# Weighed sums in three visits, one in each third of a head, with one third more between the steps of the choice and on both sides of the mixing

## The chip, the cores and the metric

The kernel runs on one core of a Trainium2 chip. The core has five engines with instruction queues of their own: TensorE (PE in the profile, its weight loads PEld), VectorE (DVE), ScalarE (ACT), GpSimd (POOL) and SyncE (SP), which here issues most of the transfers. The metric is the device time of one execution in microseconds, the median of several runs; lower is better.

## The reference

Six residual steps on an input of 8 batches x 512 tokens x 128 channels:

```python
x = x + 0.5 * _L0_ffn_ref(_layernorm(x), ...)    # mixture of 8 experts, two per token, fixed capacity
x = x + _L0_attn_ref(_layernorm(x), ...)         # 16 heads, latent keys and values, causal softmax
x = x + 0.5 * _L0_ffn_ref(_layernorm(x), ...)    # the same experts again
x = x + 0.5 * _L1_ffn_ref(_layernorm(x), ...)    # mixing with the token before, sigmoid gate, squared relu
x = x + _L1_attn_ref(_layernorm(x), ...)         # 16 heads, masked in chunks of 64, softmax
x = x + 0.5 * _L1_ffn_ref(_layernorm(x), ...)    # the same mixing again
```

In the expert step a router of three layers gives 8 logits per token; the two largest are the choice. `pos`, a sum over all tokens before, gives each chosen token its slot in the expert's 80 slots per batch, and tokens past the capacity are dropped.

## The kernel before

**Heads and thirds.** Attention is the backbone of the program. There are 16 instances (8 batches in each of two attention layers) of 16 heads, 256 heads in all. Each head is cut into three thirds, b = 0, 1, 2, by query tiles: 512 columns, then 256 and 128, then 384. A pair (n, b) of head and third is a tick, and all engines walk the same list of ticks. In a tick PE computes the scores by query of head n + 8 (`by_query`, `ps<-krep,qrep` or so in the profile, with a mask matmul in some heads), from which VectorE takes row maxima (`maxima`, tile `qmax`, L1297 and L1299). Then it computes the scores by key of head n (`by_key`), which ScalarE turns into probabilities (`weights`, tile `prob`, L1051), and GpSimd zeroes the triangle on the diagonal (`hide`, L898, semaphore `cut`). Two PSUM banks serve each kind of scores, so PE can be at most two ticks ahead of VectorE and of ScalarE.

**Weighed sums.** Four heads make a unit u. `weigh(u, b)` multiplies values and probabilities of the third b of all four heads: groups of four matmuls of 9 stationary columns, each of the four writing another 32 partitions of one PSUM bank (PV). It waits for `cut` of the unit's last head, third b. In the kernel before, all three parts run one after another at the end of the third third of head 4u + 4. When the last part is through (`pv_mm`), ScalarE copies the bank (`pvs`, L1060 and L1063), PE transposes it in the middle third of the next head (L1614), and VectorE normalizes it into `y` in the last third of that head (L1307, L1310).

**The other steps** (router, choice, dispatch, experts, combine, mixing, projections, layer norms) are laid into the ticks by a planner. A group m of two batches goes through the expert step; `choice(m, s)`, `dispatch(m, s)` and so on are lists of steps with `NEXT` between them. `lay(first, last, steps)` puts such a list into the ticks of a section: a `NEXT` moves on by at least one tick, and a step also moves on while the tick's load (tables SHARE for PE and VECTOR_SHARE for VectorE) has reached a limit, which is the smallest with which the list fits into the section. So a `NEXT` that falls where the load has moved the place already changes nothing. Within a tick every engine does the attention work first, then the steps in the order of the list. Three PSUM rooms are given to the steps in turn.

In the choice VectorE finds the two experts (`find`), writes the one-hot tile `chosen` (`mark`, L1161) and the gates (`weights`), and PE sums `chosen` over the tokens before (`pos`, `ps<-chosen,before` and `ps<-chosen,ones_b`). In the mixing PE transposes the normed batch (`turn`, L1373), VectorE mixes it with the token before (`mix`, L1252 and L1254, into tiles that are called `dispt`, `rh` or `work` in the profile, whose space they borrow), and PE multiplies it by the key weights (`ck`, `wk_t`) and the gate weights (`cr`). `mixing` is used by `last_mixing`, for the eight batches of the second mixing; the first mixing of a batch has a list of its own (`mixings`).

Of the kernel before, what the change touches and what calls it, by code (L numbers as in the profile page):

```python
# [54 lines left out]
NB = len(BANKS)  # L55
# [11 lines left out]
def macaron(nc, x, dq, uq, dkv, uk, uv, wo0, rw1, rb1, rw2, rb2, rw3, rb3, ew1, eb1, ew2, eb2,  # L67
            wq, bq, wk, bk, wv, bv, wo, bo, att_scale, w_r, w_k, w_v, mu_r, mu_k, out):
    ctx = ExitStack()
    with ctx:  # L70
# [8 lines left out]
        def sem_ring(name, n):  # L79
            return [sem(f"{name}_{i}") for i in range(n)]  # L80
# [77 lines left out]
        def bank(b, lo=0, hi=BANK, p0=0, p1=P):  # L158
            return ps[p0:p1, b * BANK + lo:b * BANK + hi]
# [161 lines left out]
        WEIGH_AT = UNIT  # L321
# [5 lines left out]
        def starts(n, at):  # L327

            u = (n - at) // UNIT
            return u if (n - at) % UNIT == 0 and 0 <= u < UNITS else None  # L330
# [34 lines left out]
        NEXT = ("next",)  # L365
# [12 lines left out]
        def norm(d, l, i):  # L378
            return [("stats", d, l, i), NEXT, NEXT, ("apply", d, l, i), NEXT, NEXT, ("turn", d, l), NEXT]
# [3 lines left out]
                    + [NEXT, ("lg", m, s), NEXT, ("lgt", m, s), NEXT])  # L383

        def choice(m, s):
            return [("split", m, s), ("exp", m, s), ("find", m, s), NEXT, ("mark", m, s), NEXT, ("weights", m, s), ("pos", m, s), NEXT]

        def dispatch(m, s):
            return ([("matrix", m, s, 0), ("matrix", m, s, 1), NEXT, ("matrix", m, s, 2), ("matrix", m, s, 3), ("gsplit", m, s),
# [18 lines left out]

        def mixing(r, s, d):
            return (norm(d, ("mixing", *r, s), r[0] + s)  # L410
                    + [("mix", r, s), NEXT, ("ck", r, s), ("cr", r, s), NEXT, NEXT, ("cv", r, s), NEXT])

        def prepare(a):
            return norm(PAIR, ("attention", a), batch_of(a)) + [("q", a), ("v", a), ("k", a), ("rep", a, 0)]
# [239 lines left out]
        mix = sem_ring("mix", PAIR)  # L654
# [33 lines left out]
        def took(*step):  # L688

            return taken[nth[step][0]], nth[step][1] + 1  # L690
# [34 lines left out]
        if True:  # L725
            with nc.Block() as block:
# [631 lines left out]
                def _(pe):  # L1358
                    def mm(o, left, right, start=True, stop=True):
                        return pe.matmul(o, left, right, start=start, stop=stop, skip_group_check=True)  # L1360
# [193 lines left out]
                    def by_query(k, b):  # L1554

                        r, h = rep_of(k)
                        f = NB * k + b
                        if k % UNIT == 0 and b == 0:
                            pe.wait_ge(laid[r], 16 * LAY_DMAS * (k // UNIT // REP_RING + 1))
                        if f == NB * THIRD_FROM + 2:  # L1560
                            pe.wait_ge(taken[0], count[0])
                        elif f >= 2:
                            pe.wait_ge(sq_use, f - 1 if f < NB * THIRD_FROM + 2 else f - 2)
                        for qt, _, size, at in BANKS[b]:
                            ins = mm(bank(query_bank(k, b), at, at + size), qrep[0:ROWS_S, r, h, qt * P:(qt + 1) * P],
                                     krep[0:ROWS_S, r, h, 0:size], True, k not in PLAIN)
                            if k in PLAIN:
                                ins = mm(bank(query_bank(k, b), at + size - P, at + size), ident_b[:, :], mask[:, T - P:T], False, True)
                        ins.then_inc(sq_mm, 1)

                    def by_key(k, b):

                        r, h = rep_of(k)
                        f, u = NB * k + b, k // UNIT
                        if k % UNIT == 0 and b == 0:
                            pe.wait_ge(max_in[u % 2], 16 * (u // 2 + 1))
                        at_end = f - NB * FOURTH_FROM
                        if at_end in (2, 3):
                            pe.wait_ge(sq_use, NB * HEADS)
                        elif f >= 2:  # L1580
                            pe.wait_ge(ex, f - 1 if at_end < 2 else f - 3)
                        for _, kt, size, at in BANKS[b]:
                            ins = mm(bank(key_bank(k, b), at, at + size), krep[0:ROWS_E, r, h, kt * P:(kt + 1) * P],
                                     qrep[0:ROWS_E, r, h, T - size:T])
                        ins.then_inc(sk_mm, 1)

                    def weigh(u, b):

                        a, h = UNIT * u // NH, UNIT * u % NH
                        if b == 0 and u % (NH // UNIT) == 0:  # L1590
                            pe.wait_ge(*took("v", a))
                        pe.wait_ge(cut, NB * (UNIT * u + UNIT - 1) + b + 1)
                        if b == 0:
                            pe.wait_ge(mt_sb, min(u + 2, UNITS))
                            if u:
                                pe.wait_ge(y_sb, u)
                        for _, kt, size, at in BANKS[b]:
                            at += PROB_AT[b]
                            for j in range(UNIT):
                                ins = mm(bank(PV, T - size, T, 32 * j, 32 * j + HD + 1), vaug[a % 2][:, kt, h + j, :],  # L1600
                                         prob[:, (UNIT * u + j) % PRING, at:at + size], b == 0, b == NB - 1)
                        ins.then_inc(pv_mm, 1)

                    def max_rows(u):
                        pe.wait_ge(max_parts, u + 1)
                        if u >= 2:
                            pe.wait_ge(y_sb, u - 1)
                        pe.transpose(max_rows_ps, qmp[:, MROWS * (u % 2):MROWS * (u % 2) + P], ident_b[:, :]).then_inc(mt_mm, 1)

                    def outputs(u):  # L1610
                        pe.wait_ge(pv_sb, u + 1)
                        for t in range(NT):
                            of = NT - 1 - t if layer_of(UNIT * u // NH) else t
                            ins = pe.transpose(bank(PV, t * P, (t + 1) * P), pvs[:, of * P:(of + 1) * P], ident[:, :])  # L1614
                        ins.then_inc(yt_mm, 1)
# [5 lines left out]
                    for n, b, steps in plan:  # L1621
                        if n is not None:
                            if n + LEAD < HEADS:
                                by_query(n + LEAD, b)
                            if 0 <= n < HEADS:
                                by_key(n, b)
                        for step in steps:
                            if step[0] in side:
                                side[step[0]](*step[1:])
                        if n is not None and b == NB - 1 and (u := starts(n, WEIGH_AT)) is not None:  # L1630
                            for part in range(NB):
                                weigh(u, part)
                        if n is not None and b == 0 and (u := starts(n, ROWS_AT)) is not None:
                            max_rows(u)
                        if n is not None and b == 1 and (u := starts(n, TURN_AT)) is not None:
                            outputs(u)
# [25 lines left out]
```

## Time and profile before

| | |
|---|---|
| median of 3 runs | 1460.23 us (1460.22 to 1464.36) |
| profiled execution | 1461.03 us, span 1459.3 us from first to last instruction |
| mean granted TensorE clock | 0.952 of 2.4 GHz |
| busy: PE, VectorE, ScalarE, GpSimd | 89%, 65%, 51%, 37% of the span |
| weighed sums on PE | 2048 matmul instructions, 64 visits |
| attention ticks | from about 149 us to 1437 us |

The busy time of PE is modelled for matmuls that overlap, so it isn't the same as work at PE's peak. The chain of waits shows which engine's work ended last, followed back from the end. In a timeline the idle time before an instruction stands behind it in brackets, with what ended it.

### The profile page before, as it was taken

How to read it: one execution, taken by the hardware profiler on the slowest of the kernel's cores; microseconds unless marked ns; L12 is line 12 of the kernel's file. 1: busy time of each engine (PE TensorE's matmuls, PEld its weight loads, DVE VectorE, ACT ScalarE, POOL GpSimd, SP SyncE). 2: the span in 40 equal slices, each digit the busy share in tenths (PEclk: the TensorE clock that was granted, in tenths of full speed). 3: DMA queues.
4: the chain of work that ended last, by engine and by line, in shares of the span. 5: the costliest groups of instructions: out<-in, count | busy, mean ns of one | idle time of the engine just before them, and what ended most of it. 6: DMA issues, size and time to landing. Idle time of an engine off the chain costs nothing.

```text
span 1459.3 us, 28296 instructions
## 1 busy us (share of the span) xinstructions
PE 1297.6 (89%) x9608; PEld 789.8 (54%) x9608; DVE 955.7 (65%) x3448; ACT 749.0 (51%) x1619; POOL 539.9 (37%) x1334
## 2 busy tenths in 40 slices
PE   6987899999999999899999889899899988888784
PEld 2464457555655565446565656456555466644442
DVE  5243665767677667866676776856767577777662
ACT  2242245456555555556555564555545555456553
POOL 1113142444344334534434442433435334344432
PEclk9899899999999999999999999899999889999998
DMA  7001110010101010111102011010101101011200
GB/s 216 1 1 35 53 35 23 35 56 34 56 32 64 27 63 35 53 42 52 52 34 70 30 44 49 29 45 25 50 34 42 46 28 47 33 63 51 76 29 8
DMA packets 45077, 65.54 MB, mean 45 GB/s; under 512 B 7123, under 2 KB 33030, under 8 KB 44934
## 3 DMA queue, kind: packets, MB, share of 16 engines
q1 hardware_dynamic: 38390, 57.42, 11.3%
q10 hardware_dynamic: 6544, 6.31, 1.4%
q8 instruction: 78, 1.28, 0.4%
q14 instruction: 65, 0.53, 0.1%
HBM read 47.20 MB, written 15.73 MB: 43 GB/s over the span
## 4 chain that ended last, share of the span: by engine, by line
PE 71%; DVE 15%; DMA 4%; issue 4%; ACT 3%; SPq 2%; POOL 1%; ACTq 0%; POOLq 0%; DVEq 0%
PE ps L1360 66%; DVE ps L1299 3%; DMA krep<-kparts 2%; DVE xn L1133 2%; PE ps L1373 2%; DVE qmax L1297 1%; PE ps L1614 1%; PE ps L1481 1%; DVE hx L1200 1%; ACT prob L1051 1%; DVE stats L1113 1%; SPq L775 1%; ACT dispt L1011 1%; DMA kparts<-kparts 1%; DVE x L1266 1%
## 5 line engine op out<-in xcount | busy, mean ns | idle before, releaser
L1051 ACT ACTIVATE prob<-ps 128x384 f32<-128x384 f32 (+1 forms) x768 | 396.4, 526 | 266.2 <-PE ps L1360 255.4
L1299 DVE CUSTOM_DVE_ANT_0 ps<-ps,mask 128x512 f32<-128x512 f32 (+3 forms) x768 | 368.4, 506 | 211.0 <-PE ps L1360 206.7
L898 POOL TENSOR_SCALAR_AFFINE_SELECT prob<-prob 128x128 f32<-128x128 f32 (+1 forms) x768 | 271.9, 359 | 625.1 <-ACT prob L1051 621.7
L1360 PE MATMUL ps<-krep,qrep 96*128 96x512 bf16 (+3 forms) x1024 | 279.4, 310 | 41.2 <-DVE qmax L1299 22.7
L1360 PE MATMUL ps<-qrep,krep 99*128 99x512 bf16 (+3 forms) x1024 | 271.9, 308 | 3.5 <-DMA qrep<-mrow 1.6
L1360 PE MATMUL ps<-rh,rw_sb 128*128 128x512 f32 x600 | 261.1, 601 | 13.2 <-issue 10.0
L1360 PEld LDWEIGHTS ps<-krep,qrep 96*128 96x128 bf16 x1024 | 97.9, 100 | 213.7 <-issue 110.2
L1297 DVE TENSOR_REDUCE qmax<-ps 128x1 f32<-128x512 f32 (+3 forms) x256 | 113.4, 483 | 69.9 <-PE ps L1360 68.4
L1360 PE MATMUL ps<-prob,vaug 128*9 128x512 f32 (+3 forms) x2048 | 158.2, 452 | 0.9 <-POOL prob L898 0.9
L1360 PEld LDWEIGHTS ps<-qrep,krep 99*128 99x128 bf16 x1024 | 91.5, 100 | 67.0 <-ACT prob L1051 24.5
L965 ACT ACTIVATE rh<-ps,bias 128x512 f32<-128x512 f32 x120 | 82.5, 688 | 67.3 <-PE ps L1360 64.4
L1360 PEld LDWEIGHTS ps<-rh,rw_sb 128*128 128x128 f32 x600 | 83.3, 174 | 46.7 <-issue 33.6
L1299 DVE DVE_READ_ACCUMULATOR2_ANT qmax<- 128x1 f32 x768 | 107.6, 140 | 0.0
L1360 PEld LDWEIGHTS ps<-prob,vaug 128*9 128x9 f32 x2048 | 51.0, 93 | 82.4 <-issue 57.5
L1360 PE MATMUL ps<-xd,ew_sb 128*128 128x160 f32 x512 | 87.4, 304 | 0.8 <-ACT xt L957 0.4
L1360 PE MATMUL ps<-hx,ew_sb 128*128 128x160 f32 x512 | 83.0, 306 | 5.0 <-DVE xt L1242 2.8
L836 POOL TENSOR_TENSOR rstd<-veps,half 128x4 f32<-128x4 f32 x48 | 48.6, 1012 | 89.3 <-DVE veps L1118 89.3
L1360 PEld LDWEIGHTS ps<-hx,ew_sb 128*128 128x128 f32 x512 | 73.6, 191 | 11.8 <-issue 8.6
L1360 PEld LDWEIGHTS ps<-xd,ew_sb 128*128 128x128 f32 x512 | 74.8, 190 | 7.2 <-ACT hx L995 1.0
L1360 PE MATMUL ps<-xt,rw_sb 128*128 128x512 f32 x128 | 75.0, 677 | 0.0
L1360 PE MATMUL ps<-work 128*128 128x320 bf16 (+2 forms) x648 | 74.5, 249 | 0.5 <-ACT work L938 0.5
L1133 DVE TENSOR_SCALAR xn<-x,mv,rstd 128x128 f32<-128x128 f32 x192 | 62.8, 391 | 5.8 <-POOL rstd L836 5.6
(212 smaller groups left out, 1793.4 us busy)
## 6 DMA issues: line engine op xcount, KB each, us to landing
qrep<-qparts SPq DMA_DIRECT2D x192, 96.0 KB
krep<-kparts SPq DMA_DIRECT2D x192, 96.0 KB
qparts<-qparts SPq DMA_DIRECT2D x16, 384.0 KB, 2.5
kparts<-kparts SPq DMA_DIRECT2D x16, 384.0 KB, 2.5
x<-L_attn_x SPq DMA_DIRECT2D x8, 256.0 KB, 7.2
ew_sb<-L_ffn_eW ACTq DMA_DIRECT2D x1, 2048.0 KB, 13.2
out<-x SPq DMA_DIRECT2D x8, 256.0 KB, 2.3
rw_sb<-L_ffn_rW ACTq DMA_DIRECT2D x1, 1024.0 KB, 6.8
```

What stands on the lines that cost most here:

```text
L775: sp.dma_start(qrep[to, r, :, :].rearrange("p h t -> p (h t)"), q_rows.rearrange("o d h t -> o d (h t)").broadcast_to([NPART, HD, UNIT * T ...
L836: pool.tensor_tensor(rstd[d][:, :], veps[d][:, :], half[:, :], ALU.pow).then_inc(ln_rstd[d], 1)
L898: pool.affine_select(out=v, in_=v, compare_op=ALU.is_ge, fill=0.0, base=0, pattern=blocks_of + [[1, P]], channel_multiplier=-1).then_inc(c ...
L965: act.activation(dst(m, s)[:, c, :], bank(room(name, m, s, c)), ACT.Relu, bias=bias[:, col + c:col + c + 1]).then_inc(taken[nth[name, m, s ...
L1011: ins = act.activation(eparts[s][:, 0, c, :], bank(b, i * P, (i + 1) * P), ACT.Identity, scale=slot_gate[s][:, c:c + 1])
L1051: act.activation(prob[:, k % PRING, PROB_AT[b]:PROB_TO[b]], bank(key_bank(k, b), 0, width(b)), ACT.Exp).then_inc(ex, 1)
L1113: ins = dve.bn_stats(stats[d][:, t, :], x_of(i)[:, t, :])
L1133: ins = dve.tensor_scalar(xn[d][:, t, :], x_of(i)[:, t, :], mv[d][:, t, 0:1], rstd[d][:, t:t + 1], ALU.subtract, ALU.mult)
L1297: ins = dve.tensor_reduce(qmax[:, u % 2, j, qt:qt + 1], v, AX.X, ALU.max)
L1299: ins = dve.tensor_tensor_reduce(out=v, in0=v, in1=mask[:, T - size:T], scale=1.0, scalar=LOWEST, op0=ALU.add, op1=ALU.max, accum_out=qmax ...
L1360: return pe.matmul(o, left, right, start=start, stop=stop, skip_group_check=True)
L1373: ins = pe.transpose(bank(b, to * P, (to + 1) * P), src[:, t, :], ident[:, :])
```

## The change

`choice` gets a `NEXT` between `weights` and `pos`, and one more behind `pos`. `mixing` gets a `NEXT` ahead of `mix` and one more behind it. `weigh(u, 0)`, `weigh(u, 1)` and `weigh(u, 2)` run at the end of the first, second and third third of head 4u + 4, each after the attention work and the steps of its tick.

```diff
         def choice(m, s):
-            return [("split", m, s), ("exp", m, s), ("find", m, s), NEXT, ("mark", m, s), NEXT, ("weights", m, s), ("pos", m, s), NEXT]
+            return [("split", m, s), ("exp", m, s), ("find", m, s), NEXT, ("mark", m, s), NEXT, ("weights", m, s), NEXT, ("pos", m, s), NEXT, NEXT]
...
         def mixing(r, s, d):
             return (norm(d, ("mixing", *r, s), r[0] + s)
-                    + [("mix", r, s), NEXT, ("ck", r, s), ("cr", r, s), NEXT, NEXT, ("cv", r, s), NEXT])
+                    + [NEXT, ("mix", r, s), NEXT, NEXT, ("ck", r, s), ("cr", r, s), NEXT, NEXT, ("cv", r, s), NEXT])
...
-                        if n is not None and b == NB - 1 and (u := starts(n, WEIGH_AT)) is not None:
-                            for part in range(NB):
-                                weigh(u, part)
+                        if n is not None and (u := starts(n, WEIGH_AT)) is not None:
+                            weigh(u, b)
```

On PE, the end of the third third of a head with a visit stands like this in the kernel before (`ps<-prob,vaug` are the weighed sums, `ps<-xt,rw_sb` is a step of the router):

```order
L1360 MATMUL ps<-krep,qrep 128x384 [waits sq_use]
L1360 MATMUL ps<-qrep,krep 128x384 [waits ex]
L1360 MATMUL ps<-xt,rw_sb 128x512 [waits taken_2]
L1360 MATMUL ps<-prob,vaug 9x512 [waits y_sb,mt_sb,cut]
L1360 MATMUL ps<-prob,vaug 9x512 x3
L1360 MATMUL ps<-prob,vaug 9x256 [waits cut]
L1360 MATMUL ps<-prob,vaug 9x256 x3
L1360 MATMUL ps<-prob,vaug 9x128 x4
L1360 MATMUL ps<-prob,vaug 9x384 [waits cut]
L1360 MATMUL ps<-prob,vaug 9x384 x3
L1360 MATMUL ps<-krep,qrep 128x512 [waits sq_use]
```

On PE, the same head in the changed kernel, from the end of its first third to the beginning of its third:

```order
L1360 MATMUL ps<-xt,rw_sb 128x512 [waits taken_1,taken_0]
L1360 MATMUL ps<-prob,vaug 9x512 [waits y_sb,mt_sb,cut]
L1360 MATMUL ps<-prob,vaug 9x512 x3
L1360 MATMUL ps<-krep,qrep 128x256 [waits sq_use]
L1360 MATMUL ps<-krep,qrep 128x128
L1360 MATMUL ps<-qrep,krep 128x256 [waits ex]
L1360 MATMUL ps<-qrep,krep 128x128
L1360 MATMUL ps<-xt,rw_sb 128x512 [waits taken_0]
L1360 MATMUL ps<-prob,vaug 9x256 [waits cut]
L1360 MATMUL ps<-prob,vaug 9x256 x3
L1360 MATMUL ps<-prob,vaug 9x128 x4
L1360 MATMUL ps<-krep,qrep 128x384 [waits sq_use]
```

The first two parts moved two thirds and one third ahead; score matmuls stand between the parts now. The last part (9x384) keeps its place.

On PE, `pos` of the second batch of group 3 stands in the kernel before in the third of 384 columns, one third behind the one in which VectorE marks `chosen`:

```order
L1360 MATMUL ps<-xt,rw_sb 128x512 [waits taken_0]
L1360 MATMUL ps<-krep,qrep 128x384 [waits sq_use]
L1360 MATMUL ps<-qrep,krep 128x384 [waits ex]
L1360 MATMUL ps<-chosen,before 128x8 [waits taken_2,pick_1]
L1360 MATMUL ps<-chosen,ones_b 128x8
```

On PE, the same place in the changed kernel:

```order
L1360 MATMUL ps<-xt,rw_sb 128x512 [waits taken_0]
L1360 MATMUL ps<-krep,qrep 128x384 [waits sq_use]
L1360 MATMUL ps<-qrep,krep 128x384 [waits ex]
L1360 MATMUL ps<-xt,rw_sb 128x512 [waits taken_1]
L1360 MATMUL ps<-krep,qrep 128x512 [waits sq_use]
L1360 MATMUL ps<-qrep,krep 128x512 [waits ex]
L1360 MATMUL ps<-chosen,before 128x8 [waits taken_2,pick_1]
L1360 MATMUL ps<-chosen,ones_b 128x8
```

`pos` moved behind the scores of the next head's first third. In the second batches of groups 5, 6 and 7 it moves in the same way; in the other twelve choices its tick is the one that it had.

On VectorE, the mixing of one batch (tile `work`) stands before the maxima of a first third (512 columns) in the kernel before:

```order
L1299 ISA ps,qmax<-ps,mask 128x384 [waits sq_mm]
L1299 ISA qmax 128x1
L1252 TENSOR_TENSOR work<-xt 128x512 [waits taken_2,filled_1]
L1254 SCALAR_TENSOR_TENSOR work<-work,bias,xt 128x512 [waits dve_chain]
L1254 SCALAR_TENSOR_TENSOR work<-work,bias,xt 128x512
L1299 ISA ps,qmax<-ps,mask 128x512 [waits sq_mm]
```

On VectorE, the same place in the changed kernel:

```order
L1299 ISA ps,qmax<-ps,mask 128x384 [waits sq_mm]
L1299 ISA qmax 128x1
L1299 ISA ps,qmax<-ps,mask 128x512 [waits sq_mm]
L1299 ISA qmax 128x1
L1252 TENSOR_TENSOR work<-xt 128x512 [waits taken_1,filled_1]
L1254 SCALAR_TENSOR_TENSOR work<-work,bias,xt 128x512 [waits dve_chain]
```

`mix` moved behind the maxima of that first third. On PE its key matmul moved by two thirds, from behind the scores of the first third to behind those of the third.

## Rows read from the trace of the kernel before

**Rows 1.** The page's busy times, share of the span, instructions.

```profile
PE 1297.6 (89%) x9608; PEld 789.8 (54%) x9608; DVE 955.7 (65%) x3448; ACT 749.0 (51%) x1619; POOL 539.9 (37%) x1334
```

**Rows 2.** The chain that ended last, shares of the span by engine.

```profile
PE 71%; DVE 15%; DMA 4%; issue 4%; ACT 3%; SPq 2%; POOL 1%; ACTq 0%; POOLq 0%; DVEq 0%
```

**Rows 3.** PE's waits: who waited for whom, us in total, times, longest.

```profile
PE ps L1373 <- DVE xn L1133: 25.1, 9, 8.6
PE ps L1360 <- DVE qmax L1299: 22.7, 24, 2.4
PE ps L1360 <- DVE chosen L1161: 18.7, 9, 4.9
...
PE ps L1360 <- DVE qmax L1297: 10.4, 14, 2.0
```

**Rows 4.** The waits of all engines, the same columns.

```profile
DVE ps L1299 <- PE ps L1360: 206.7, 196, 3.9
...
ACT pvs L1063 <- PE ps L1360: 81.2, 32, 3.9
```

**Rows 5.** Busy times by stretch: PE, PEld, DVE, ACT, POOL, clock, DMA.

```profile
709.68:713.64 3.96, 3.96 (x28) 3.47 (x28) 3.12 (x13) 1.97 (x4) 2.61 (x10) 1.00 0.19 63
713.64:715.91 2.27, 2.27 (x33) 0.78 (x32) 0.38 (x1) 0.00 (x0) 0.00 (x0) 1.00 0.19 78
715.91:730.58 14.67, 13.19 (x67) 6.47 (x63) 10.91 (x40) 9.05 (x24) 7.75 (x19) 1.00 0.03 9
```

**Rows 6.** Timeline of PE around one visit: start us, us, instruction.

```profile
713.28 0.43 PE L1360 MATMUL ps<-hx,ew_sb 128*128 128x160 f32 x2
...
713.41 0.30 PE L1360 MATMUL ps<-hx,ew_sb 128*128 128x160 f32 x1
713.64 0.60 PE L1360 MATMUL ps<-prob,vaug 128*9 128x512 f32 x1
...
715.16 0.83 PE L1360 MATMUL ps<-prob,vaug 128*9 128x384 f32 x8
...
715.48 0.51 PE L1360 MATMUL ps<-prob,vaug 128*9 128x384 f32 x4
715.92 0.39 PE L1360 MATMUL ps<-krep,qrep 96*128 96x512 bf16 x1
...
716.14 0.38 PE L1360 MATMUL ps<-qrep,krep 99*128 99x512 bf16 x1
```

**Rows 7.** Timeline of PE: waits in later thirds of heads with a visit.

```profile
261.81 0.50 PE L1360 MATMUL ps<-krep,qrep 96*128 96x384 bf16 x1 [2.38 <-DVE qmax L1299]
...
1353.05 0.78 PE L1373 MATMUL ps<-ident,xn 128*128 128x128 f32 x3 [2.95 <-DVE xn L1133]
...
1404.49 0.47 PE L1373 MATMUL ps<-ident,xn 128*128 128x128 f32 x1 [1.17 <-DVE xn L1133]
```

**Rows 8.** Timeline at 1292 us: GpSimd's cut, PE's next third.

```profile
1292.38 0.41 POOL L898 TENSOR_SCALAR_AFFINE_SELECT prob<-prob 128x256 f32<-128x256 f32 x1
...
1292.96 0.34 PE L1360 MATMUL ps<-krep,qrep 96*128 96x384 bf16 x1 [0.33 <-DVE qmax L1297]
```

**Rows 9.** Timeline of PE: the first matmul of `pos` in four choices.

```profile
333.58 0.18 PE L1360 MATMUL ps<-chosen,before 128*128 128x8 bf16 x1 [0.60 <-DVE chosen L1161]
...
484.72 0.18 PE L1360 MATMUL ps<-chosen,before 128*128 128x8 bf16 x1 [2.12 <-DVE chosen L1161]
...
806.34 0.18 PE L1360 MATMUL ps<-chosen,before 128*128 128x8 bf16 x1 [3.08 <-DVE chosen L1161]
...
1162.72 0.19 PE L1360 MATMUL ps<-chosen,before 128*128 128x8 bf16 x1 [1.93 <-DVE chosen L1161]
```

**Rows 10.** Timeline of PE: the key matmul of the mixing, three of six.

```profile
780.14 1.13 PE L1360 MATMUL ps<-dispt,wk_t 128*128 128x512 f32 x2 [0.26 <-DVE dispt L1254]
...
873.37 1.22 PE L1360 MATMUL ps<-work,wk_t 128*128 128x512 f32 x1 [3.54 <-DVE work L1254]
...
1360.16 1.12 PE L1360 MATMUL ps<-dispt,wk_t 128*128 128x512 f32 x2 [1.50 <-DVE dispt L1254]
```

**Rows 11.** Busy times by stretch, as in rows 5; the clock is third from the end.

```profile
807.00:814.00 7.00, 5.55 (x22) 2.53 (x21) 6.90 (x26) 2.66 (x5) 4.39 (x11) 0.51 0.08 32
872.00:879.00 7.00, 5.63 (x25) 3.89 (x26) 4.04 (x10) 2.56 (x5) 2.57 (x4) 0.52 0.01 2
```

## The prediction

> **What bounds the kernel now.** I read the page first: TensorE (PE) is busy 89% of the span, VectorE 65%, ScalarE 51% [rows 1], and of the chain of work that ended last PE holds 71% and VectorE 15% [rows 2]. The reader is to see that PE sets the pace, with VectorE as the engine that PE waits for: in PE's own list of waits the sources are `xn` 25.1 us, `qmax` 22.7 and 10.4 us, `chosen` 18.7 us, all on VectorE [rows 3]. Then I looked at one visit of the weighed sums in order of time. The visit from 713.64 to 715.91 us is 2.27 us in which PE is full, VectorE works 0.38 us and ScalarE and GpSimd nothing; in the 14.67 us of the three heads after it PE is busy 13.19 us and VectorE 10.91 us [rows 5]. ScalarE waits a total of 81.2 us for the end of visits in one layer alone, and VectorE 206.7 us for scores [rows 4]. So there is a burst that starves the others; the question is whether PE, which is the bound, gets anything out of spreading it.
>
> **The change part by part.** *Three visits in place of one.* No matmul is added. A visit has 16 matmuls of 9 stationary columns, four beside one another in the array. What changes is how often PE passes from full-width matmuls to these and back: once per unit before, three times now. The rows show what a passage costs. Two matmuls of the expert step follow one another after 0.13 us (713.28 to 713.41); from the second of them to the first weighed-sum matmul it is 0.23 us (713.41 to 713.64), so the entry costs 0.10 us. Inside the visit the two groups of 384 columns start 0.32 us apart (715.16 to 715.48); from the second group to the next score matmul it is 0.44 us (715.48 to 715.92), so the exit costs 0.12 us. A passage from one full-width matmul to another costs nothing: 512 bf16 columns at 2.4 GHz are 0.21 us, and the next one starts 0.22 us later (715.92 to 716.14) [rows 6]. I take 0.20 us for an entry and an exit together, two more pairs per unit, and 63 of the 64 units (the last one falls in thirds that are empty, where the parts stand side by side): 63 x 2 x 0.20 = 25 us on PE. The bounds are 0, if PE would have waited at each of these places anyway, and 28 us with the 0.22 us of this visit.
>
> The Trainium skill has a rule here that speaks against the change: the page "TensorEngine Tiling (Array Packing)", section Key Properties, says that changing the tiling mode, not only the tile, drains the engine. The trace agrees: the passages in and out of the 9-column form, and only they, show a loss. By the rule the sum is the one made here; were there no drain, it would lack the 25 us and come out at some 1445 us.
>
> What hides some of it: the first part now stands at the end of a head's first third and the second at the end of the second, so waits of PE in the second and third thirds of these heads are met by work that used to come later. In the trace 24 waits of PE fall there, 17.0 us in all (without one on `chosen`, which is counted below): the first 2.38 us, on `qmax` at 261.81, the longest 2.95 us, on `xn` at 1353.05, the last 1.17 us at 1404.49 [rows 7]. A wait in the second third can shrink by the first part (0.87 us and its passages, 1.05 us), one in the third third by both parts (some 1.9 us); wait by wait that is 12 us at most. I take 9.
>
> Does a part now wait for GpSimd? The part of a third reads probabilities that GpSimd has cut for the head before, three thirds earlier. That was so for the last part before, too; it is new for the first two. The nearest case is the second third at 1292: GpSimd's cut runs from 1292.38 to 1292.79, and PE is through with that third at 1292.96 [rows 8]. So in the trace of before no part would have had to wait, the margin being 0.17 us there. Cost: 0. Were GpSimd late, PE's scores behind the part would wait too, and with them VectorE and ScalarE.
>
> The normalization, the transposes behind it and the row of maxima keep their places; the third part ends where the visit ended. ScalarE's copy of the sums waits less, which costs or gives nothing while ScalarE is not waited for.
>
> *One third more in the choice.* By the order, `pos` on PE moves one third back only in four places (batch groups 3, 5, 6 and 7, second batch); elsewhere the planner had it one third later already. These four are the long waits on `chosen`: 2.12 us at 484.72, 3.08 at 806.34, 1.93 at 1162.72, and one of 2.11 between the last two. Where `pos` already stands a third later the wait is 0.60 us (333.58) [rows 9]. So 9.24 us become some 2.4: 6.8 us at most.
>
> *One third more on both sides of the mixing.* The key matmul waits for `mix` on VectorE. Six such waits lie in the eight places that change: 0.26 us at 780.14, 3.54 at 873.37, 1.50 at 1360.16, and three between, of 1.11, 1.94 and 1.50 us, in all 9.85 us [rows 10]. A third outside a visit lasts 14.67 / 9 = 1.6 us [rows 5], and none can shrink by more: 7.6 us at most. The last mixing of all has nothing beside it and gains nothing.
>
> Together 14.4 us at most. I take half, 7 us: these are waits for VectorE, which has its queue of maxima either way; a PE that no longer stands at `pos` comes sooner to a score matmul whose bank VectorE has not read. The steps behind the choice also come two thirds later in a section of fixed length and are laid more densely (the planner raises the load that it allows per third in groups 3, 5 and 6), for which I count nothing.
>
> After two of these waits the granted clock falls to the 1.2 GHz level: 0.51 in the 7 us from 807, 0.52 in the 7 us from 872 [rows 11]. With shorter waits such a stretch may go. PE is busy 5.55 and 5.63 us in them, so that each gives back 2.8 us at most; with three shorter stretches like them that is 10 us. I leave it out of the sum, since what is left of the waits may still bring the clock down, and put it in the range.
>
> One thing may be lost: the visit of before left VectorE with an empty queue at the start of the next head. Now some 0.9 us of weighed sums stand there. I bound it at 6 us, 0.1 us per unit, as an estimate from the 1.9 us that VectorE idles in this visit [rows 5], most of which it will still have in the three shorter parts; 0 in the sum.
>
> **Sum:** +25 - 9 - 7 = +9 us, against the profiled execution's 1461.0 us (span 1459.3 us), which lies 0.8 us above the median of the runs, 1460.2 us. Forecast: 1469 us, slower by 0.6%.
>
> **The rivals.** *VectorE is the real bound, and the passages are hidden.* For it: the 206.7 us that VectorE waits for scores [rows 4], and that the four longest sums in PE's list of waits are all VectorE's [rows 3]. Against: in the 3.96 us of the same head before the visit PE is busy all of the time [rows 5]. Then the 25 us cost at most 5, and the waits of choice and mixing go in full: 5 - 9 - 14 = -18, some 1443 us, with the clock less; with half of it some 1450. It decides this way if PE's idle time in the first two thirds is over 0.3 us per unit. Chance 0.21. The page "Perfetto Trace Analysis" of the Trainium skill, section Identifying the Most-Contended Engine, takes this side: it doesn't trust matmul busy time and judges PE by the busy share of its weight loads, here 54% against VectorE's 65% [rows 1].
>
> *The gains of choice and mixing come in full and meet the passages:* 25 - 9 - 14 = +2, or some us less with the clock: 1455 to 1464 us, no change. For it: the 0.60 us at 333.58 shows that a third is enough. Chance 0.22.
>
> *Nothing is hidden:* VectorE is behind in the thirds after the parts, the waits of the other steps come back in other places: 25 + 6 - 4 = +27, 1487 us; it takes over from +15 on. Chance 0.17.
>
> *The change doesn't spread the work,* since a part waits for GpSimd: then PE stands in the first third too. The 0.17 us margin [rows 8] is the only tight one; under 0.02, and within the case above.
>
> **How the numbers follow.** Forecast 0.40, slower still 0.17, no change 0.22, faster 0.21. About 0.3%, 4.4 us, is what a measurement of this kernel can tell from no change. Faster 0.21, same 0.22, slower 0.57. The range leaves out the far ends, below 1451 (a part of the first rival) and above 1484: 1451 to 1484.
>
> **What would show it.** Right: PE shows an entry and an exit of 0.1 us each around every part, 192 passages in; the waits on `chosen` at the four places are near 0.6 us; ScalarE's waits for `pvs` fall to about a third; the time per unit rises by 0.2 to 0.3 us in the stretches without a choice or mixing. Wrong: units without any of these steps that get shorter, passages without a loss, or waits on `qmax` that fall by more than 10 us. A new wait on GpSimd's cut ahead of a part would make the third rival worse.

## The result and the profile after

The changed kernel takes 1455.19 us (median; 1453.78 to 1455.45), the kernel before in the same comparison 1461.08 us (1460.22 to 1464.36). The ratio is 0.9959, with a 95% interval of 0.9940 to 0.9978: faster by 0.4%, 3 to 9 us. The forecast was 1469 us and slower. The profiled execution took 1455.45 us with a span of 1452.9 us and a mean granted clock of 0.965 (before: 1461.03, 1459.3, 0.952).

On the page of the kernel after, these are the lines that answer to [rows 1, 2], and the group of the weighed sums (busy time, mean ns of one, idle time before it):

```profile
PE 1306.2 (90%) x9608; PEld 763.3 (53%) x9608; DVE 955.1 (66%) x3448; ACT 755.6 (52%) x1619; POOL 543.5 (37%) x1334
...
PE 70%; DVE 14%; DMA 5%; ACT 4%; issue 4%; SPq 2%; POOL 1%; ACTq 0%; POOLq 0%; DVEq 0%
...
L1360 PE MATMUL ps<-prob,vaug 128*9 128x512 f32 (+3 forms) x2048 | 179.2, 447 | 0.9 <-POOL prob L898 0.9
```

PE still sets the pace. Ahead of the 2048 weighed-sum matmuls (each of the 16 of a unit stands in the profile as two instructions) there is one wait of 0.9 us, for GpSimd's cut. It belongs to the last unit and was there before, so the new places of the parts add no wait of that kind.

The waits of the kernel after, as in [rows 3, 4] (us in total, times, longest):

```profile
DVE ps L1299 <- PE ps L1360: 210.5, 244, 2.4
...
ACT pvs L1063 <- PE ps L1360: 24.8, 26, 1.5
...
PE ps L1373 <- DVE xn L1133: 21.4, 8, 8.5
...
PE ps L1360 <- DVE qmax L1299: 20.1, 20, 2.1
...
PE ps L1360 <- DVE chosen L1161: 11.3, 7, 4.9
...
PE ps L1360 <- DVE qmax L1297: 7.1, 9, 2.0
...
PE ps L1360 <- DVE dispt L1254: 6.6, 7, 2.3
```

`chosen` falls from 18.7 to 11.3 us, and ScalarE's wait for the sums in one layer (L1063) to under a third, 81.2 to 24.8. VectorE waits for scores as long as before, in more and shorter pieces (196 waits of up to 3.9 us, now 244 of up to 2.4).

PE around the second part of one visit, timeline of the kernel after, the places that answer to [rows 6]:

```profile
699.90 0.43 PE L1360 MATMUL ps<-hx,ew_sb 128*128 128x160 f32 x2
...
700.04 0.30 PE L1360 MATMUL ps<-hx,ew_sb 128*128 128x160 f32 x1
700.26 0.38 PE L1360 MATMUL ps<-prob,vaug 128*9 128x256 f32 x1
...
700.70 0.40 PE L1360 MATMUL ps<-prob,vaug 128*9 128x128 f32 x8
...
700.81 0.29 PE L1360 MATMUL ps<-prob,vaug 128*9 128x128 f32 x4
701.04 0.34 PE L1360 MATMUL ps<-krep,qrep 96*128 96x384 bf16 x1
701.21 0.33 PE L1360 MATMUL ps<-qrep,krep 99*128 99x384 bf16 x1
```

From expert matmul to expert matmul it is 0.14 us, into the part 0.22 (entry 0.08); from one group of 128 columns to the next 0.11, out of the part 0.23 (exit 0.12). Over all 183 passages of the trace that can be told apart the medians are 0.09 us in and 0.10 us out. Where the cut had come before the preceding weight load, the entry loses the same 0.09 us, so it is not a hidden wait for GpSimd.

`pos` in the timeline of the kernel after, at the places of [rows 9]:

```profile
484.35 0.18 PE L1360 MATMUL ps<-chosen,before 128*128 128x8 bf16 x1 [0.60 <-DVE chosen L1161]
...
812.95 0.18 PE L1360 MATMUL ps<-chosen,before 128*128 128x8 bf16 x1 [0.89 <-DVE chosen L1161]
...
988.92 0.18 PE L1360 MATMUL ps<-chosen,before 128*128 128x8 bf16 x1 [0.60 <-DVE chosen L1161]
...
1164.79 0.17 PE L1360 MATMUL ps<-chosen,before 128*128 128x8 bf16 x1
```

The waits of 2.12, 3.08, 2.11 and 1.93 us are now 0.60, 0.89, 0.60 and none.

So most signs that the prediction named for being right are there, and yet the kernel is faster. Two don't fit. A unit (the four heads from one visit to the next) in which nothing else changes takes 0.45 us more, not 0.2 to 0.3, as the next section shows. And a sign that it named for being wrong is there too: heads 100 to 104, which have no matmul of `pos` or of the mixing, 131 matmuls and the full clock in both traces, take 16.96 us where they took 19.11. The experiments look for the term that is missing.

### The profile page after: what moved, and what is told of

Same layout as the page of the kernel before. It is cut to its first block, busy times and chain, and to the rows that moved or that the text cites. A ratio compares the mean times of both kernels' runs of the same rounds, so it can differ in the third digit from the quotient of the medians.

```text
span 1452.9 us, 28296 instructions
## 1 busy us (share of the span) xinstructions
PE 1306.2 (90%) x9608; PEld 763.3 (53%) x9608; DVE 955.1 (66%) x3448; ACT 755.6 (52%) x1619; POOL 543.5 (37%) x1334
## 4 chain that ended last, share of the span: by engine, by line
PE 70%; DVE 14%; DMA 5%; ACT 4%; issue 4%; SPq 2%; POOL 1%; ACTq 0%; POOLq 0%; DVEq 0%
PE ps L1360 65%; DVE ps L1299 3%; DMA krep<-kparts 2%; PE ps L1373 1%; PE ps L1614 1%; DVE xn L1133 1%; PE ps L1481 1%; ACT prob L1051 1%; DVE qmax L1297 1%; DVE stats L1113 1%; DVE hx L1200 1%; SPq L775 1%; DMA kparts<-kparts 1%; DMA rb_sb<-L_ffn_rb 1%; ACT dispt L1011 1%
## 5 line engine op out<-in xcount | busy, mean ns | idle before, releaser
L1299 DVE CUSTOM_DVE_ANT_0 ps<-ps,mask 128x512 f32<-128x512 f32 (+3 forms) x768 | 369.4, 506 | 213.0 <-PE ps L1360 210.5
L898 POOL TENSOR_SCALAR_AFFINE_SELECT prob<-prob 128x128 f32<-128x128 f32 (+1 forms) x768 | 274.9, 362 | 608.2 <-ACT prob L1051 605.6
L1360 PE MATMUL ps<-krep,qrep 96*128 96x512 bf16 (+3 forms) x1024 | 278.1, 309 | 37.8 <-DVE qmax L1299 20.1
L1360 PEld LDWEIGHTS ps<-krep,qrep 96*128 96x128 bf16 x1024 | 93.6, 99 | 244.7 <-issue 133.1
L1360 PE MATMUL ps<-prob,vaug 128*9 128x512 f32 (+3 forms) x2048 | 179.2, 447 | 0.9 <-POOL prob L898 0.9
L1299 DVE DVE_READ_ACCUMULATOR2_ANT qmax<- 128x1 f32 x768 | 108.2, 141 | 0.0
L1360 PEld LDWEIGHTS ps<-prob,vaug 128*9 128x9 f32 x2048 | 37.8, 90 | 92.0 <-issue 47.7
L1360 PE MATMUL ps<-xt,rw_sb 128*128 128x512 f32 x128 | 71.6, 648 | 0.4 <-DVE xt L1242 0.4
```

Of the source, the lines that this page charges most:

```text
L898: pool.affine_select(out=v, in_=v, compare_op=ALU.is_ge, fill=0.0, base=0, pattern=blocks_of + [[1, P]], channel_multiplier=-1).then_inc(c ...
L1299: ins = dve.tensor_tensor_reduce(out=v, in0=v, in1=mask[:, T - size:T], scale=1.0, scalar=LOWEST, op0=ALU.add, op1=ALU.max, accum_out=qmax ...
```

## The experiments

Two theories. The **passages theory** is the prediction's: each part costs PE an entry and an exit, so the split by itself loses, and what is gained lies in choice and mixing. The **spreading theory** is its first rival: the parts feed the other engines evenly, PE's waits shrink, and the passages are hidden.

### Each part of the change by itself

`e1_visits`: the split of the visits alone.

```diff
-if n is not None and b == NB - 1 and (u := starts(n, WEIGH_AT)) is not None:
-    for part in range(NB):
-        weigh(u, part)
+if n is not None and (u := starts(n, WEIGH_AT)) is not None:
+    weigh(u, b)
```

> The kernel before with the visits split alone; choice and mixing as before. Passages theory (each part pays an entry and an exit on PE, little of it is hidden; the gain of the whole change lies in choice and mixing): slower, some 25 us, 1479 to 1489 us, about 0.4 us more for each unit. Spreading theory (the parts fill waits of PE and feed VectorE and ScalarE, passages are hidden): 1450 to 1461 us.

Measured: 1456.79 us, ratio 0.9961 (0.9942 to 0.9981). The split alone gains 6 us, where the passages theory wanted a loss of some 25: here the prediction's sum breaks. Does it mean that passages cost nothing? The distance between the first score matmuls of heads 20 and 24 answers, a unit in which PE has no wait and the full clock in both traces. PE's timeline before:

```profile
297.51 0.38 PE L1360 MATMUL ps<-krep,qrep 96*128 96x512 bf16 x1
...
318.55 0.38 PE L1360 MATMUL ps<-krep,qrep 96*128 96x512 bf16 x1
```

The same two matmuls in `e1_visits`:

```profile
290.63 0.38 PE L1360 MATMUL ps<-krep,qrep 96*128 96x512 bf16 x1
...
312.12 0.38 PE L1360 MATMUL ps<-krep,qrep 96*128 96x512 bf16 x1
```

21.04 us before, 21.49 now: two more pairs of passages cost 0.45 us, 0.22 a pair. The same can be read for all 63 such distances in both traces, from head -8 (below 0 there are scores by query alone) to head 244. In the 45 units that have no half-clock stretch in either trace, the split costs 10.8 us in all; in the 36 of them whose waits change by less than 0.2 us, +0.31 us each on average (median 0.44; a few get shorter). In the other 18 units it gains 10.0 us, and these hold 29.9 us less of half clock and 4.8 us less of waits. So the price is paid in most units whose clock is full; the gain is where the clock was half. The changed kernel itself divides in the same way: in 42 units without half clock it loses 15.4 us, in the other 21 it gains 20.4, and these hold 35.1 us less of half clock and 19.5 less of waits. One such place, windows of the kernel before (columns as in rows 5; the clock is third from the end):

```profile
261.00:268.00 7.00, 6.19 (x39) 1.71 (x40) 3.16 (x16) 1.09 (x2) 1.68 (x7) 0.51 0.19 72
```

and of `e1_visits`, first the timeline with the wait that answers to the first of [rows 7], then the window round it:

```profile
258.39 0.34 PE L1360 MATMUL ps<-krep,qrep 96*128 96x384 bf16 x1 [0.55 <-DVE qmax L1299]
```

```profile
255.00:268.00 13.00, 12.16 (x150) 8.39 (x151) 10.74 (x40) 5.85 (x12) 6.15 (x18) 1.00 0.14 50
```

The wait of 2.38 us is 0.55, and the 7 us at the 1.2 GHz level (0.51) that began beside it are gone.

`e2_choice` and `e3_mixing`: the two `NEXT` of the choice alone, and those of the mixing alone.

```diff
-("weights", m, s), ("pos", m, s), NEXT]
+("weights", m, s), NEXT, ("pos", m, s), NEXT, NEXT]
```

> The kernel before with the two steps of the choice alone. Passages theory: some 18 us faster (3 us ahead of the first head, 3.5 us each in groups 3 and 6, 6 us in group 7, 2 us in group 5), 1440 to 1447 us. Spreading theory: the waits on chosen fall but are given back, 1455 to 1461 us.

```diff
-+ [("mix", r, s), NEXT, ("ck", r, s), ("cr", r, s), NEXT, NEXT, ("cv", r, s), NEXT])
++ [NEXT, ("mix", r, s), NEXT, NEXT, ("ck", r, s), ("cr", r, s), NEXT, NEXT, ("cv", r, s), NEXT])
```

> The kernel before with the two steps around the mixing alone. Passages theory: some 12 us faster, 1446 to 1452 us. Spreading theory: 1456 to 1461 us.

`e4_no_visits`: both together, one visit as before.

> The changed kernel with the three parts of the weighed sums in one visit again, so choice and mixing together. Passages theory: the gains add up and no passage is paid: 1425 to 1436 us, faster than both kernels. Spreading theory: slower than the changed kernel, 1455 to 1465 us.

Measured: the choice 1456.54 us, 0.9975 (0.9950 to 1.0000), unclear against no change; the mixing 1452.18 us, 0.9936 (0.9912 to 0.9961); both 1451.17 us, 0.9932 (0.9907 to 0.9956). The passages theory had the gain of both at 25 us and more. The two together bring 10, hardly more than the mixing alone, and outside the expectations of both theories. PE's waits in `e2_choice` show a part of what it gives back:

```profile
PE ps L1360 <- DVE qmax L1299: 29.6, 31, 1.8
PE ps L1360 <- DVE chosen L1161: 11.5, 8, 4.9
```

`chosen` loses 7.2 us against [rows 3], `qmax` of L1299 gains 6.9. `e4_no_visits` is 4 us faster than the changed kernel, in intervals that overlap: beside choice and mixing the split is not seen to bring its 6 us again.

### The price of a passage, and the place of the visit

`e5_same_third`: the kernel before, with the three parts all in the third third, ahead of the scores by query, behind them, and at the end. Two more pairs of passages, no part moved to another third.

```diff
+u = starts(n, WEIGH_AT) if b == NB - 1 else None
+if u is not None:
+    weigh(u, 0)
...
+if u is not None:
+    weigh(u, 1)
...
-for part in range(NB):
-    weigh(u, part)
+weigh(u, 2)
```

> The kernel before with three visits that all lie in the third third (behind the scores by query, behind the scores by key, behind the steps): the passages of the change without its spreading over thirds. Passages theory: 0.4 us more in a unit without waits, 25 us in all, less the waits of the third third that the first two parts now stand ahead of (9 us) and their share of the clock: 1470 to 1482 us, slower than before. Spreading theory (passages cost nothing, only the spreading counts): 1456 to 1464 us, as before.

`e8_four_visits`: the changed kernel, with the second part cut in two around the scores of its third. One more pair.

```diff
+if b == 1 and (u := starts(n, WEIGH_AT)) is not None:
+    weigh(u, 1, BANKS[1][:1])
...
-    weigh(u, b)
+    weigh(u, b, BANKS[1][1:] if b == 1 else None)
```

> The changed kernel with the second part cut in two: its 256 columns behind the scores by query of the second third, its 128 columns at the end. One pair of passages more and nothing else. Passages theory: 63 times 0.2 us, some 12 us slower than the changed kernel, 1464 to 1470 us, since the waits there are met already. Spreading theory: no difference, 1452 to 1458 us.

Measured: 1467.18 us, 1.0051 (1.0033 to 1.0068), for three parts in one third: slower than before. And 1467.00 us, 1.0036 (1.0014 to 1.0058), for four visits, 11.8 us over the changed kernel. The unit between heads 20 and 24 in `e8_four_visits`:

```profile
295.23 0.38 PE L1360 MATMUL ps<-krep,qrep 96*128 96x512 bf16 x1
...
316.94 0.38 PE L1360 MATMUL ps<-krep,qrep 96*128 96x512 bf16 x1
```

21.71 us, 0.21 more than the changed kernel's 21.50:

```profile
296.05 0.38 PE L1360 MATMUL ps<-krep,qrep 96*128 96x512 bf16 x1
...
317.55 0.38 PE L1360 MATMUL ps<-krep,qrep 96*128 96x512 bf16 x1
```

63 x 0.21 = 13 us. With this the spreading theory falls as well. Passages cost about what the prediction said, and they are not hidden.

`e5_same_third` lies between its two expectations, and this tells something: a part of its price came back although its waits hardly changed. In its 36 quiet units (full clock, waits within 0.2 us) it loses 0.36 us each, 23 us over 63 units; all of PE's waits together fall by 1.7 us; yet the kernel is only 7.4 us slower. Some 14 us came back by something else. What changed is the clock: the half-clock stretches that begin in the attention ticks hold 51 us, where they held 92 before, and PE is busy for about 90% of them. With 41 us less of half clock, half of the 90% is up to 18 us, an estimate from these figures.

The rule of the Trainium skill ("TensorEngine Tiling (Array Packing)", Key Properties) that a change of tiling mode drains the engine agrees with both runs, at 0.21 to 0.22 us for a pair of passages.

`e6_two_visits`: choice and mixing, with the first two parts at the end of the second third and the last at the end of the third. One more pair.

```diff
-if n is not None and b == NB - 1 and (u := starts(n, WEIGH_AT)) is not None:
-    for part in range(NB):
+if n is not None and b >= 1 and (u := starts(n, WEIGH_AT)) is not None:
+    for part in ((0, 1) if b == 1 else (2,)):
```

> Choice and mixing as in the changed kernel; the weighed sums in two visits, the first two parts at the end of the second third, the last at the end of the third. Passages theory: one pair more than with one visit (12 us), less the waits of the third third (some 8 us with their clock): between the one-visit kernel and the changed one, 1451 to 1456 us. Spreading theory: faster than the one-visit kernel, under 1449 us.

`e7_one_earlier`: choice and mixing, with one visit, at the end of the second third.

```diff
-if n is not None and b == NB - 1 and (u := starts(n, WEIGH_AT)) is not None:
+if n is not None and b == 1 and (u := starts(n, WEIGH_AT)) is not None:
```

> Choice and mixing as in the changed kernel; one visit with all three parts at the end of the second third. No passage more than with the visit one third later, and the waits of the third third (twice 2.9 us on xn, some on qmax) are met: 1443 to 1450 us by the passages theory, unless the last part now waits for GpSimd's cut, which comes one third closer (0.3 to 1 us per unit, 1460 us or more). Spreading theory: as the one-visit kernel, 1449 to 1453 us.

Measured: 1450.63 us, 0.9927 (0.9902 to 0.9951), and 1453.92 us, 0.9951 (0.9928 to 0.9973). Neither can be told from `e4_no_visits`. The early visit waits 0.9 us in all for GpSimd, as the late one does, and misses its expectation by 4 us. `e6_two_visits` falls between its two. Half the split costs half the passages (+0.23 us in the quiet unit) and hides half as much (waits in the second and third thirds of visit heads 13.1 us, against 20.1 in `e4_no_visits` and 5.2 in the changed kernel).

### The granted clock

The time of one kernel varies from run to run, and with it the mean clock. Over 85 runs of the kernel before it lies between 0.948 and 0.958, and 0.01 of it goes with 10 us (fits to the four sets of runs give 8 to 12; to single kernels with fewer runs they scatter more). That a row allows it can be worked out: 0.01 of the clock is 0.02 of the span, 29 us, at half clock, in which at most 14.6 us of full-clock work are lost. The mean clock over the runs of each kernel:

| kernel | clock | us |
|---|---|---|
| before | 0.953 | 1460 to 1462 |
| `e2_choice`, `e3_mixing`, `e4_no_visits` | 0.959, 0.959, 0.962 | 1456.5, 1452.2, 1451.2 |
| `e1_visits`, after | 0.966, 0.965 | 1456.8, 1455.2 |
| `e5_same_third`, `e8_four_visits` | 0.966, 0.969 | 1467.2, 1467.0 |

Every kernel with split visits runs at a higher clock, also the two that take longer than before. From 0.953 to 0.966 is some 13 us by this slope, which is about what was missing.

### Shared gains, and the third behind `pos`

`e9_mix_visits`: the mixing and the three visits, the choice as before.

> Mixing and the three visits together, the choice as before. Shared-clock theory (the split pays 25 us for its passages, and its gains are about 14 us of hidden waits and a granted clock that the mixing alone has already raised from 0.953 to 0.959): the split is worth about +3 to +5 us on top of the mixing alone, so 0.996 to 0.998 of before, mean clock about 0.966, and no run of it below the mixing alone. Additive theory (each change has a gain of its own, 0.9936 and 0.9961): 0.990 of before, about 1446 us, clock above 0.970.

Measured: 1454.42 us, 0.9958 (0.9938 to 0.9977), clock 0.968. The gains of mixing (0.9936) and split (0.9961) don't add up; beside the mixing the split brings nothing that can be told (2 us slower, in intervals that overlap). The shared-clock theory holds on the clock and nearly on the ratio, not on single runs, the fastest of which (1446.4 us) is below all of the mixing alone (1448.2).

`e10_half_choice`: the mixing, and in the choice only the third ahead of `pos`, with one visit. `e11_half_alone`: that third and nothing else. `e12_half_visits`: the changed kernel without the third behind `pos`.

```diff
-("weights", m, s), NEXT, ("pos", m, s), NEXT, NEXT]
+("weights", m, s), NEXT, ("pos", m, s), NEXT]
```

> The mixing's thirds and, in the choice, only the third between the gates and the sum over the tokens before; no third behind it; one visit as before. Dense-laying theory (what the choice gives back comes from its second added third, which pushes dispatch and experts into fewer thirds of a fixed section): 0.989 to 0.991 of before, 1443 to 1448 us, and the end of the section of group 3 no later than in the kernel before. Own-queue theory (a TensorE that no longer stands at the sum comes sooner to a score matmul whose bank VectorE has not read, so the waits move to the row maxima whatever follows): 0.992 to 0.995, 1449 to 1453 us, waits on the row maxima of L1299 above 25 us as with the whole choice.

> The kernel before with one added third in the choice, between the gates and the sum over the tokens before; nothing behind it, mixing and visit as before. Theory of the second third (the whole choice gains little, 0.9975, only because its third behind the sum lays dispatch and experts more densely; the third ahead of the sum is worth some 11 us by itself, as the mixing with it shows, 22 less 10): 0.991 to 0.993 of before, 1446 to 1450 us. Rival (the 22 us of choice and mixing together are more than their parts, since the order of the planner meets fewer waits only with both): 0.995 to 0.998, 1454 to 1458 us.

> The changed kernel without the third behind the sum over the tokens before: three visits, the mixing's two thirds, one third in the choice. If the third behind the sum costs the same here as beside one visit, 11 us: 0.988 to 0.989 of before, 1442 to 1445 us, some 4 us above the same kernel with one visit, because the price of the passages (25 us) stays, and hidden waits (14 us) and the granted clock (from 0.962 to about 0.967) give back some 20. If three visits already fill the waits that the dense laying makes, the third behind the sum costs little here: 0.993 to 0.996, 1450 to 1455 us.

Measured: `e10_half_choice` 1440.01 us, 0.9850 (0.9823 to 0.9877); `e11_half_alone` 1450.41 us, 0.9940 (0.9921 to 0.9958), between its two expectations; `e12_half_visits` 1437.12 us, 0.9846 (0.9824 to 0.9869). The last is 18 us faster than the changed kernel by the medians, 16 by the ratios, with one `NEXT` less. It and `e10_half_choice` are faster than either of their expectations, and both beat the two kernels of this study by over 1%, and three visits or one make no difference between them that can be told. So the third behind `pos` is what held the choice back. Its price isn't one number: by the ratios it is 5 us with the choice alone (`e2_choice` and `e11_half_alone`), 12 beside the mixing at the same clock of 0.962 (`e4_no_visits` and `e10_half_choice`), and 16 beside both. The own-queue theory falls by its time, though its sign is there: `e10_half_choice` keeps 27.9 us of waits on `qmax` (L1299) and is fast all the same. One sign of the other theory fails as well: the five microseconds that are lost in heads 76 to 80, at the end of group 3's section, are lost in `e10_half_choice` too.

What the third behind `pos` costs is seen in the eight heads from 60 to 68, where dispatch and experts of a group lie. The window of these heads in the kernel after, and three waits in its timeline:

```profile
488.67:535.28 46.61, 43.50 (x326) 28.64 (x325) 29.09 (x105) 25.27 (x56) 15.50 (x40) 1.00 0.12 41
```

```profile
508.24 0.38 PE L1481 MATMUL ps<-ident_b,work 128*128 128x128 bf16 x4 [0.26 <-ACT dispt L947]
...
510.43 1.32 PE L1360 MATMUL ps<-hx,ew_sb 128*128 128x160 f32 x8 [0.64 <-ACT dispt L947]
...
513.42 0.81 PE L1360 MATMUL ps<-xd,ew_sb 128*128 128x160 f32 x4 [0.38 <-ACT dispt L947]
```

The window of the same heads in `e12_half_visits`:

```profile
484.77:527.70 42.93, 42.11 (x326) 28.70 (x325) 28.57 (x104) 25.32 (x56) 15.14 (x40) 1.00 0.12 40
```

The same 326 matmuls at the same clock take 46.61 us, or 42.93 without the third. In the longer one PE stands between steps that are laid too closely, for ScalarE's copies (`dispt` L947, three waits of 1.28 us) and others like them; in the shorter one none of these three is there. The pair `e4_no_visits` and `e10_half_choice` shows the same 3.7 us at these heads, and each of the two pairs 3.1 us in heads 156 to 164. Some other units are 1.6 to 2.5 us shorter with the third. The profiled spans differ by 11.2 us, the medians by 18; the clock (0.965 against 0.970) accounts for some 5, and the rest of it I have not placed.

## Why the prediction was wrong

**The step that failed** is the one on the clock: the prediction saw half-clock stretches beside the waits of choice and mixing, bounded their return at 10 us, left it "out of the sum" and kept it for the range alone. In its place: the mean clock went from 0.953 to 0.965, some 12 us. With a term of that size the sum of +9 comes out below zero. Its reason, that what is left of the waits may still bring the clock down, held only in part: in the trace of before 15 half-clock stretches begin in the attention ticks, 92 us in all, and after there are 10 with 58 us. PE is busy for 88% of the 92 us, so that the 34 us are worth up to 15 us (an estimate). And the prediction tied the clock to choice and mixing alone. Four of the 15 begin in heads with a visit, during or just behind long waits (261, 1353 and 1404 us in [rows 7], and 1295), and it counted none of them; the split by itself raised the clock as far as the whole change (0.966).

| term | prediction | runs |
|---|---|---|
| passages | +25 | +28 at 0.45 us per unit; +20 at the 0.31 us of the 36 quiet units |
| waits hidden in visit heads | -9, cap 12 | -12 (17.0 to 5.2 us, without `chosen`) |
| waits on `chosen` and L1254 | -7, cap 14.4 | -7.4 and -7.0, all of the cap |
| denser steps behind the choice | 0 | +13, from the 18 us of `e12_half_visits` less 5 of the clock; +12 by `e4_no_visits` and `e10_half_choice` |
| granted clock | 0 | -12 |
| sum | +9 | -5 (with +20 for the passages); measured -5.9 (-8.8 to -3.2) |

Without the clock the measured terms add up to +7 (20 - 12 - 14 + 13), near the forecast's +9, and that is luck: 10 us more of waits went than were counted, and 13 us came for steps that were counted as nothing.

**Passages** were right in kind and nearly in size, 0.20 us a pair predicted, 0.21 to 0.22 in the unchanged unit and 0.16 on average over the 36 quiet ones. **Hidden waits** were mis-sized: wait by wait nearly all of the cap came, not three quarters. **Choice and mixing**: the removed waits went in full, 14 us and not the half, but of that the denser steps behind the choice, for which the prediction counted "nothing", took some 13 back. VectorE's queue, the reason given for the half, took 6.9 us in `e2_choice`, and yet `e10_half_choice` is fast with nearly the same waits (27.9 us). **GpSimd's cut**: no new wait, as predicted, but the margin was misread. In [rows 8] PE stands for 0.33 us ahead of 1292.96, so it was through with its third at 1292.63, and GpSimd's cut ended 0.16 us later, not 0.17 us earlier. **VectorE's reserve** of at most 6 us didn't show: PE's waits on `qmax` fell from 33.1 to 27.2 us.

**The rivals.** VectorE as the real bound had the right sign for a wrong reason: were passages hidden, neither quiet units nor `e5_same_third` and `e8_four_visits` would be longer. The judgement by the busy share of weight loads, one of the two measures of PE that the page "Perfetto Trace Analysis" of the Trainium skill names (Identifying the Most-Contended Engine), pointed to that rival; the trace doesn't bear it out here, since with 54% PEld busy each 0.2 us of drain on PE still lengthened the unit by 0.2 us. The second rival, full gains that meet the passages "or some us less with the clock", came nearest: 1455 to 1464 us, for 1455.2. But the ratio 0.9959 lies just past the 0.3% that bound no change, and it came so near without the 13 us of the denser steps and with little of the clock, so this is luck in part.

**The sum rests on an estimate:** a slope of about 10 us for 0.01 of clock, since no run holds the clock fixed; and its term for the denser steps is a difference of two medians, the changed kernel's own among them. Kernels without that term test the rest. With the named waits of each trace, 20 us for a split and the same slope, the sum is -5 for `e1_visits` (20 - 12 - 13; measured -5.7), -11 for `e3_mixing` (-5 - 6; -9.4), -23 for `e10_half_choice` (-13 - 10; -22), -22 for `e12_half_visits` (20 - 12 - 13 - 17; -22.5) and +3 for `e5_same_third` (20 - 4 - 13; +7.4). For `e9_mix_visits` it is -12 (20 - 12 - 5 - 15), and -6 was measured.

A count of all of PE's waits, and not of the named ones alone, closes most of that. In the changed kernel all waits fall from 153.5 to 138.7 us, by 15, though the named ones fall by 26: the other 12 are waits that arose elsewhere, and they stand in for the denser steps. In `e9_mix_visits` all waits fall by 11 and not by 17. With 10 us for a pair of passages, all waits and the clock of the same profiled execution, the sum is -8 for the changed kernel (its span is 6.4 us shorter), -2 for `e1_visits` (-2.3), -8 for `e9_mix_visits` (-7.2), +1 for `e5_same_third` (+4.1) and -14 for `e12_half_visits` (-17.6). It misses most for `e7_one_earlier`, -10 (-4.2), and `e8_four_visits`, -10 (-2.6); what these two lack stays open.

## What to carry to other kernels

Where a kernel's mean granted clock is well below 1, it is a term of the sum with a price of its own, read from the spread of the runs: it can be larger than what the edit gains in the end (here 12 us against 6). A list of signs that an edit should leave must include the clock, or most of them can come true beside a wrong time. Count all waits of the engine that sets the pace, since those that go in one place can come back in another. And a step that is moved back in a section of fixed length is paid for by what comes behind it: add the wait's remedy without the spare room, and see whether half of it is enough.

## What was not expected of the hardware

Three parts in the same third (`e5_same_third`) hide little (4.2 us of waits in heads with a visit, 1.7 in all) and yet raise the mean clock from 0.953 to 0.966, as much as the split over three thirds; a fourth visit raises it to 0.969. In the traces that split over thirds, half-clock stretches hardly begin in heads with a visit any more (before 4, `e1_visits` 0, after 1, `e8_four_visits` 0), but in `e5_same_third` there are 5. So shorter waits can explain a part of the higher clock at most, and what else raises it with split visits was not settled.
